# Partition-wide maxima and sums through a TensorE matmul instead of a GpSimd reduction, in a decoder layer

### Which function is being tuned?

```python
def _fp8_quant_dequant(x):
    amax = jnp.max(jnp.abs(x))                 # over the whole tensor
    scale = FP8_E4M3_MAX / jnp.maximum(amax, EPS)
    q = jnp.clip(x * scale, -FP8_E4M3_MAX, FP8_E4M3_MAX).astype(jnp.float8_e4m3fn)
    return q.astype(jnp.float32) / scale
def ternarize_weight(w):
    abs_mean = jnp.maximum(jnp.mean(jnp.abs(w)), 1e-05)
    thr = 0.7 * abs_mean
    ...
x = _layernorm(x + _L0_attn_ref(x, ...))       # B, S, D = 4, 256, 256; 16 heads
x = _layernorm(x + _L0_xattn_ref(x, ctx, mask))   # both operands through _fp8_quant_dequant
x = _layernorm(x + _L0_ffn_ref(x, w_fc, w_proj))  # both weights through ternarize_weight
```

### Which lines change?

The three reductions over partitions leave GpSimd. For a maximum, `spread` multiplies the column, repeated 128 times, with the identity, so that every partition of a PSUM bank holds all 128 values in its row, and VectorE takes the maximum of that row. For the weight sums a matrix of ones is multiplied with the two columns, and ScalarE copies the result out of PSUM. The warm-up ahead of the second maximum goes from 68 matmuls to 28 before it and 18 behind it. A new constant `ones_f` is set by GpSimd.

```diff
 WARM_MAXIMA = 4
-WARM_SCALE = 68
+WARM_SCALE = 28
+WARM_SPREAD = 18
 WARM_TURNED = 4
...
         ident_f = sb("ident_f", [P, P])
+        ones_f = sb("ones_f", [P, P])
         mask_qk = sb("mask_qk", [P, 2, P], BF16)
...
         wsum = sem("wsum")
+        ctx_rows, w_total, w_sums, x_rows = (sem(n) for n in ("ctx_rows", "w_total", "w_sums", "x_rows"))
         kvq_done, tern_done, ctx_scaled, kv_scaled, kv_magic = (sem(n) for n in (
...
             nc.gpsimd.memset(v_ones[:], 1.0).then_inc(consts, 1)
+            nc.gpsimd.memset(ones_f[:], 1.0)
             nc.gpsimd.memset(expo[:], -0.5)
...
                 third_part(n)
-
-            pool.wait_ge(ctx_max, 1)
-            nc.gpsimd.partition_all_reduce(sc[:, 1:2], sc[:, 0:1], P, bass.bass_isa.ReduceOp.max)\
-                .then_inc(ctx_all, 1)
...
                                     op=ALU.add).then_inc(xres_done, 1)
-            pool.wait_ge(wsum, 2)
-            step(nc.gpsimd.partition_all_reduce(sc[:, 4:6], sc[:, 2:4], P, bass.bass_isa.ReduceOp.add))
-
+            pool.wait_ge(w_sums, 1)
             step(nc.gpsimd.tensor_scalar(sc[:, 14:16], sc[:, 4:6], 1.0 / (D * F), 1e-5, ALU.mult, ALU.max))
...
             rstds(B - 1)
-            pool.wait_ge(x_max, 1)
-            nc.gpsimd.partition_all_reduce(sc[:, 11:12], sc[:, 10:11], P, bass.bass_isa.ReduceOp.max)\
-                .then_inc(x_all, 1)
-
             def scale_x1(n):
...
                         copy_values(b)
+                    if p == 3 and not prev:
+                        copy_weight_sums()
                     if p == 4 and prev:
...
                             send_max(b + 1, 0)
+
+            def copy_weight_sums():
+
+                act.wait_ge(w_total, 1)
+                nc.scalar.activation(sc[:, 4:6], ps[:, BANK_Y, 0:2], ACT.Copy).then_inc(w_sums, 1)
...
                 values_out(n)
+            dve.wait_ge(ctx_rows, 1)
+            v.tensor_reduce(sc[:, 1:2], ps[:, BANK_Y, 0:P], AX.X, ALU.max).then_inc(ctx_all, 1)
             dve.wait_ge(ctx_all, 1)
...
             v.tensor_reduce(sc[:, 10:11], amax[:], AX.X, ALU.max).then_inc(x_max, 1)
+            dve.wait_ge(x_rows, 1)
+            v.tensor_reduce(sc[:, 11:12], ps[:, BANK_Y, 0:P], AX.X, ALU.max).then_inc(x_all, 1)
             dve.wait_ge(x_all, 1)
...
+            def spread(column, arrived, signal):
+
+                pe.wait_ge(arrived, 1)
+                mm(ps[:, BANK_Y, 0:P], column.to_broadcast([P, P]), ident_f[:], start=True, stop=True)\
+                    .then_inc(signal, 1)
+
             def project_qk(n):
...
                 wait(pe, qk_f32, n - 3)
+                if n == 7:
+                    pe.wait_ge(ctx_all, 1)
                 for c in range(DC):
...
                         max_to_rows(b, 1)
+                    if p == 3 and not prev:
+                        pe.wait_ge(wsum, 2)
+                        mm(ps[:, BANK_Y, 0:2], ones_f[:], sc[:, 2:4], start=True, stop=True).then_inc(w_total, 1)
                     if p in (3, 5, 7):
...
             pe.wait_ge(consts, 3)
+            spread(sc[:, 0:1], ctx_max, ctx_rows)
             pe.wait_ge(stacked[0], 12 * 16)
...
             keep_warm(WARM_SCALE, F1_BANKS[0])
+            spread(sc[:, 10:11], x_max, x_rows)
+            keep_warm(WARM_SPREAD, F1_BANKS[0])
             for n in range(B + 2):
```

### What does the profiler show before the change?

How to read it: one execution, slowest core, us unless ns; L and a number is a source line. 1 busy time by engine, 2 the same in 40 slices (tenths; PEclk the granted TensorE clock), 3 DMA queues, 4 the chain that set the end, 5 groups by cost and what they waited for, 6 DMA issues and landing times.

```text
span 198.9 us, 3341 instructions
## 1 busy us (share of the span) xinstructions
PE 147.8 (74%) x1128; PEld 100.7 (51%) x1128; DVE 117.5 (59%) x257; ACT 82.6 (42%) x159; POOL 71.6 (36%) x105
## 2 busy tenths in 40 slices
PE   7787907965096699998998989398753676989660
PEld 5237604443074557675876655267531464537440
DVE  0121544379627379958966896835242978666770
ACT  2274020598034344645554574110010164899233
POOL 7526000257400255001001059801007862665733
PEclk9999995899559799999999999958965599999797
DMA  5899999999999000000000000000000000000033
GB/s 181 271 142 100 179 156 349 250 188 210 171 213 172 25 2 3 2 3 2 1 1 2 2 6 2 0 0 3 0 0 0 0 0 3 0 0 2 5 104 105
DMA packets 13829, 14.21 MB, mean 71 GB/s; under 512 B 1532, under 2 KB 12860, under 8 KB 13804
## 3 DMA queue, kind: packets, MB, share of 16 engines
q1 hardware_dynamic: 11632, 12.19, 30.0%
q10 hardware_dynamic: 1816, 1.54, 4.8%
q0 software_dynamic: 368, 0.30, 1.7%
HBM read 6.39 MB, written 1.05 MB: 37 GB/s over the span
## 4 chain that ended last, share of the span: by engine, by line
PE 31%; DMA 15%; DVE 14%; issue 12%; ACT 12%; POOL 10%; SPq 3%; ACTq 1%; DVEq 0%; POOLq 0%
DMA stack_q<-negm_T 7%; PE ps L931 4%; DMA stack_k<-parts 4%; DMA wqk<-w_qk 4%; PE ps L1000 3%; PE ps L973 3%; PE ps L959 3%; PE ps L962 3%; SPq L244 3%; POOL rstd L331 3%; ACT qk_r L571 3%; PE ps L974 2%; ACT qk_t L567 2%; PE ps L1149 2%; ACT parts L554 2%
## 5 line engine op out<-in xcount | busy, mean ns | idle before, releaser
L652 DVE TENSOR_REDUCE negm<-ps 128x6 f32<-128x768 f32 x32 | 30.0, 953 | 22.3 <-PE ps L962 15.5
L489 ACT ACTIVATE pT<-ps 128x384 f32<-128x384 f32 x64 | 28.2, 488 | 26.0 <-PE ps L976 25.7
L973 PE MATMUL ps<-mask_kq,ident 128*128 128x256 bf16 x64 | 18.8, 294 | 12.7 <-DMA stack_q<-negm_T 10.3
L959 PE MATMUL ps<-mask_qk,ident 128*128 128x256 bf16 x64 | 19.1, 299 | 6.7 <-DMA stack_k<-parts 6.5
L324 POOL TENSOR_SCALAR ve<-mv 128x2 f32<-128x2 f32 (+1 forms) x13 | 4.7, 359 | 45.6 <-DVE mv L719 45.3
L921 PE MATMUL ps<-mask_qk,ident 128*128 128x256 bf16 x140 | 20.1, 297 | 0.6 <-DVE x_res L799 0.6
L962 PE MATMUL ps<-stack_k,stack_q 99*128 99x256 bf16 (+1 forms) x64 | 19.0, 297 | 0.0
L974 PE MATMUL ps<-stack_q,stack_k 102*128 102x256 bf16 (+1 forms) x64 | 18.7, 292 | 0.0
L305 POOL TENSOR_TENSOR parts<-qk_r,parts 128x512 bf16<-128x512 f32 x8 | 9.4, 1182 | 24.3 <-ACT parts L450 24.3
L931 PE MATMUL ps<-xT,wqk 128*128 128x512 f32 x32 | 16.4, 649 | 1.2 <-DMA wqk<-w_qk 1.2
L921 PEld LDWEIGHTS ps<-mask_qk,ident 128*128 128x128 bf16 x140 | 14.7, 107 | 3.9 <-issue 1.3
(11 more groups left out here) (123 smaller groups left out, 307.1 us busy)
## 6 DMA issues: line engine op xcount, KB each, us to landing
stack_q<-parts SPq DMA_DIRECT2D x24, 128.0 KB, 8.3
stack_k<-parts SPq DMA_DIRECT2D x24, 128.0 KB, 8.4
xT<-x_tr SPq DMA_DIRECT2D x2, 512.0 KB, 9.0
kv_ctx<-ctx_in ACTq DMA_DIRECT2D x1, 1024.0 KB, 19.8
x_res<-x_nat SPq DMA_DIRECT2D x1, 1024.0 KB, 10.0
y<-parts SPq DMA_DIRECT2D x3, 256.0 KB, 2.1
wfc<-w_fc SPq DMA_DIRECT2D x1, 640.0 KB, 10.1
wpj<-w_proj SPq DMA_DIRECT2D x1, 640.0 KB, 12.2
```

The lines of the kernel that those rows point to most:

```text
L489: nc.scalar.activation(pT[:, i % P_SLOTS, :], ps[:, BANK_ST + i % 2, 0:TRI], ACT.Exp)\
L652: v.tensor_reduce(negm3[:, 2 * p:2 * p + 2, :], ps[:, bank:bank + 2, 0:TRI].rearrange("p e (a k) -> p e a k", k=P), AX.X, ALU.max, negate= ...
L959: mm(diag(bank), ident[:], mask_qk[:], start=True, stop=False, skip_group_check=True)
L973: mm(diag(bank), ident[:], mask_kq[:], start=True, stop=False, skip_group_check=True)
```

### How long did it take before?

| What | Value |
|---|---|
| Timed runs | 202.63 us median of 3 (196.42, 202.63, 206.67) |
| Span of the profiled execution, from its first to its last instruction | 198.9 us |
| Busy: TensorE, VectorE, ScalarE, GpSimd | 74%, 59%, 42%, 36% |
| Chain that ended last: TensorE, DMA, VectorE, "issue", ScalarE, GpSimd | 31%, 15%, 14%, 12%, 12%, 10% |
| Mean granted TensorE clock | 0.883 |

### Did it help?

The edit saved 3.4% of the run time.

The kernel after takes 191.44 us (median of 4 runs, 189.37 to 192.53); the kernel before took 199.57 us beside it (median of 4, 196.42 to 206.67). The ratio, taken over the fast runs of both kernels alone, is 0.966, with a 95% interval of 0.959 to 0.974. The profiles shown are of single executions with spans of their own, so I compare stretches inside the traces and not whole spans.

What follows compares the result with a forecast made beforehand. Of the three places only the maximum of x was taken to lie on the chain that sets the end. VectorE's second unit starts 10 us earlier, less 0.7 us, net 9.3 us: from 202.63 to 193 us, range 187 to 198.

Steps and rivals of the forecast that it cites:

- The result comes sooner: At the maximum of x: VectorE's scale starts at 139.2 instead of 143.12 us, 3.9 us earlier.
- GpSimd is free to scale at once: After the scale: GpSimd scales from 139.8 us, so VectorE's second unit loses its 6.16 us wait and starts at 142.7 us.
- The 0.7 us that the sum took off: At VectorE's rounding: 0.7 us deducted because GpSimd and VectorE now overlap and the first cross product becomes the next wait.
- The early places are nearly free: Context's maximum and weight sums: earlier arrival buys nothing, GpSimd waits 3.66 us anyway; TensorE and ScalarE gain under 1 us work.
- The sum: Whole kernel: second unit 10 us earlier, less 0.7 us, net 9.3 us; what follows moves up unchanged, 202.63 to 193 us.
- GpSimd's standstill would come back at the first scaling: Slower case at GpSimd's first scaling of x1: the standstill is not the reduction's; about 205 us, slower given 0.02.
- TensorE's in-order list would hold up the score maxima: Same slower case: TensorE's stream, waiting for context's maximum and weight sums, delays score maxima; about 205 us, slower given 0.02.

### Why was the prediction right?

The cause of the gain is that GpSimd no longer has to go into a partition reduction and back at the maximum of x. It stood still for 6.05 us ahead of that reduction (for the first 1.7 us of them its operand was not there yet) and for 7.59 us behind it, before it could scale the second of the four units that VectorE rounds. With two such reductions left in the changed kernel, unread, the kernel took 203.74 us, 1.013 times the kernel before (interval 0.998 to 1.028), although VectorE had the scale as early as in the full change; the two followed each other within 0.39 us, so it is the passage to and from this kind of instruction that costs, not the reduction. The Trainium skill has the first half of this: its page "GPSIMD Engine Reference", section "Instruction dispatch", gives about 6 us (5.95 us measured) of loading ahead of the first call to a freshly loaded GpSimd routine, with no instruction of its own in a profile. The traces agree in size, with 5.69 to 6.05 us of "issue" ahead of the reduction of x in four kernels; in the kernel before this was the third reduction and not the first. What fills the gaps, loading or something else, is not shown in any of them.

**The result comes sooner: 3.9 us forecast, 3.88 measured.** Between VectorE's row maximum (its largest value in each partition) and its scale lay 4.78 us before and 0.90 us after. The forecast put the product, read and hand-overs at 0.9 us, with 0.35 us for the product. That the sum came out so exactly is partly luck: the 0.35 us were read from a row of four f32 transposes, the product itself took 0.49 us, and the rest less than was allowed for it. The early scale needed the shorter warm-up: with 68 matmuls ahead of the product VectorE waited 4.54 us for TensorE, and the stretch from the row maximum to the end was 4.6 us longer than in the full change. The early scale by itself would have bought nothing: with the two unread reductions left in, the scale also came after 0.90 us, and that stretch was 59.5 us, against 58.3 to 60.6 us where GpSimd both reduced and scaled.

**GpSimd is free to scale at once: 6.2 us forecast, 5.4 measured.** VectorE's second unit followed the scale by 9.67 us before and by 4.29 us after. With GpSimd's reduction kept and VectorE scaling all units itself, so that only this second wait went, the stretch from the row maximum to the end shrank from 58.3-58.9 to 53.2 us. The forecast let the first unit take its old 3.5 us; it took 4.24 us with GpSimd scaling at the same time, and 3.50 us again where GpSimd stood still meanwhile (147.65 to 151.15 us, with the unread reductions). The 0.7 us that the sum took off for this overlap and the first cross product covered it.

**The early places are nearly free.** This held within about 1%. With the context's maximum and the weight sums alone on TensorE the ratio was 0.999 (interval 0.989 to 1.008). GpSimd stood still there as well (6.20 and 6.95 us around the weight sums before), but mostly in time that it would otherwise have spent waiting: without those reductions it waited 11.36 us for ScalarE at that place, and then 7.58 instead of 3.66 us for VectorE.

**The sum.** 9.3 us were forecast, from 202.63 us, the middle one of three runs, to 193 us; from the later median of 199.57 us the same sum gives 190.3 us, and 191.44 us were measured. The second unit started 9.3 us sooner behind the row maximum (14.45 us before, 5.19 us after); from its start to the end all other traces need 44.4 to 45.4 us, and the one before 46.1 us, 44.4 us without its slow last matmuls. So the gain is made ahead of that unit. From the row maximum to the end the traces give 10.7 us (60.6 to 49.9), of which 1.7 us were TensorE's slower last matmuls in that one trace before; 8.4 to 9.0 us are left. The medians give 8.1 us (199.57 to 191.44), the ratio 3.4% (2.6 to 4.1%), which is 5 to 8 us. Why the ratio stands below the traces is open: the kernel's time ahead of the maximum of x moves by more than the difference, and a cost of the early products of up to 1.6 us lies within the interval of the kernel that has them alone. The maximum of x alone on TensorE took 191.23 us beside 202.70 us of the kernel before, so nothing else of the change is needed for the result.

**What was feared.** That GpSimd's standstill would come back at the first scaling did not happen: its wait there was for VectorE's scale (3.23 us), not for "issue". That TensorE's in-order list would hold up the score maxima, for the context's maximum, is not seen in the time of the kernel with the early parts alone; the traces leave it open, since the four with these parts reached the row maximum at 140.79 to 146.75 us and the three without at 138.12 to 142.13 us.

### What carries over to other kernels?

Look at the idle time on both sides of a rare GpSimd instruction, not at its own time: the partition reduction shows as 0.38 us and cost 8 to 9 us, and a wait of VectorE behind it was put down to an ordinary scaling. Here such a reduction cost next to nothing where GpSimd would have waited anyway, and 8 to 9 us where it sat between two pieces of GpSimd work that something waits for; one TensorE product that turns 128 values into a row and one VectorE read that reduces it took 0.9 us with the hand-overs. An operation that is moved into an engine's in-order list needs its place there cleared as well: 40 more warm-up matmuls ahead of it cost about half of the gain.

### What did the runs show of the hardware that was not expected?

The way back to ordinary instructions cost GpSimd more than the way in: 7.40 to 7.59 us of "issue" behind the reduction of x in three traces, against 5.69 to 6.05 us ahead of it in four. The way in does not wait for the operand: with the maximum of x alone moved, the context's maximum was ready at 25.37 us (23.08 + 2.29) and its reduction on GpSimd ran 1.39 us later, 5.82 us after GpSimd's last ordinary instruction.

```profile
23.08 2.29 DVE L634 TENSOR_REDUCE sc<-kv_ctx 128x1 f32<-128x2048 f32 x1 [4.26 <-DMA kv_ctx<-ctx_in]
...
26.76 0.38 POOL L314 PARTITION_ALL_REDUCE sc<-sc  x1 [5.82 <-issue]
```

In the kernel before, the operand came 5.6 us after that last instruction, and the reduction ran 0.14 us behind it. So the way in can pass in time that GpSimd would spend waiting for the operand.

VectorE and GpSimd were slower side by side on the f32 tiles in SBUF: beside GpSimd's scaling the first unit's mask step on VectorE took 0.80 instead of 0.43 us and its subtraction 1.06 instead of 0.69 us, while the two steps between them took their usual 0.43 and 0.69 us; GpSimd's three scalings took 6.66 instead of 6.01 us. The Trainium skill, page "Advanced Engine Details and Errata", section "Mode Summary", notes that VectorE's second SBUF port is shared with GpSimd, so that GpSimd's instructions and VectorE's two-port instructions block each other. The rows agree in kind; that the port is the reason is not shown, and the subtraction, which has two input tensors, lost time as well.

Much of the spread of these traces arises ahead of the maximum of x: its row maximum came between 138.12 and 146.75 us in seven traces. TensorE's waits for the DMA that brings the score maxima into rows were 10.3 us in the trace that came there at 138.34 us, 17.6 us in the one at 146.75 and 11.2 to 14.0 us in the other five; they go with the spread, and no run tests whether they make it.
